# A sparse and a windowed attention layer on eight cores: the value products of the first attention are done for three or four banks of probabilities at once

## What was changed

The value steps of a tile's banks are put into groups: its first three banks, then four at a time, with a rest of three. A group's value steps are issued one after another, after the scores of the bank that is two further on than the group's last (VALUES_LAG); where that bank lies in the next unit they are issued there, and the groups left over at the very end come last. The probabilities have 8 buffers in place of 6. The ternary cut writes one of its two selections into its result buffer and the other over the magnitudes, so one pair of buffers is left out; its instructions keep their number and sizes.

```diff
+def value_groups():
+    out = []
+    for T in range(4):
+        mine = [k for k, b in enumerate(A_BANKS) if b[0] == T]
+        out.append(mine[0:3])
+        rest = mine[3:]
+        out += [rest[i:i + 4] for i in range(0, len(rest), 4)]
+    return out
+
+A_GROUPS = value_groups()
+VALUES_LAG = 2
...
-        NP = 6
+        NP = 8
...
+                def value_group(u, group):
+                    for k in group:
+                        if not (A_BANKS[k][1] == "f" and A_BANKS[k][2] % 2 == 0):
+                            values(u, k)
+
+                due_values = [(NBANK * u + group[-1] + VALUES_LAG, u, group) for u in range(UA) for group in A_GROUPS]
...
                         scores(u, k)
-                        if k >= 2 and not (A_BANKS[k - 2][1] == "f" and A_BANKS[k - 2][2] % 2 == 0):
-                            values(u, k - 2)
+                        for at, vu, group in due_values:
+                            if at == NBANK * u + k:
+                                value_group(vu, group)
...
-                    values(u, NBANK - 2)
-                    values(u, NBANK - 1)
+                for at, vu, group in due_values:
+                    if at >= NBANK * UA:
+                        value_group(vu, group)
...
-        self.raw, self.mags, self.negs = pair("raw"), pair("abs"), pair("neg")
+        self.raw, self.mags = pair("raw"), pair("abs")
...
-            nc.vector.tensor_scalar(mags[i][:], raw[i][:], thr[:, i:i + 1], mean[:, i:i + 1],
+            nc.vector.tensor_scalar(self.done[i], raw[i][:], thr[:, i:i + 1], mean[:, i:i + 1],
                                     ALU.is_gt, ALU.mult).then_inc(self.s_v, 1)
-            nc.vector.tensor_scalar(negs[i][:], raw[i][:], nthr[:, i:i + 1], mean[:, i:i + 1],
+            nc.vector.tensor_scalar(mags[i][:], raw[i][:], nthr[:, i:i + 1], mean[:, i:i + 1],
                                     ALU.is_lt, ALU.mult).then_inc(self.s_v, 1)
...
-            nc.vector.tensor_tensor(self.done[i], mags[i][:], negs[i][:], ALU.subtract).then_inc(self.s_v, 1)
+            nc.vector.tensor_tensor(self.done[i], self.done[i], mags[i][:], ALU.subtract).then_inc(self.s_v, 1)
```

More of the change, by code:

```diff
@@ L1377, in cut @@
     def cut(self, ve, total):
-        nc, mags, negs, raw, mean, thr, nthr = self.nc, self.mags, self.negs, self.raw, self.mean, self.thr, self.nthr
+        nc, mags, raw, mean, thr, nthr = self.nc, self.mags, self.raw, self.mean, self.thr, self.nthr
         def step(n, op):
```

## The program it belongs to

```python
# x: (4, 1024, 256); 32 heads, 8 key heads (units), 4 query heads (groups) in each, head size 8
def attn_a(x):                       # "first attention"
    qkv = x @ w_qkv
    ck, cv = compress(k), compress(v)            # one row for each block of 16 keys, and a memory row
    csim = where(cmask, q @ ck.T * SCALE, NEG)
    c_out = softmax(csim) @ cv                   # branch "c": compressed
    imp = softmax(csim[..., 1:].mean(axis=2))    # mean over the 4 groups
    sel_vals, sel_idx = top_k(imp, 8)            # 8 blocks of 16 keys, and the query's own block
    f_out = softmax(where(fmask, rq @ fk.T * SCALE, NEG)) @ fv      # branch "f": selected blocks
    s_out = softmax(where(smask, rq @ window_k.T * SCALE, NEG)) @ window_v   # branch "w": window of 64
    gates = sigmoid(x @ w_gate + b_gate)
    return (gates0 * c_out + gates1 * f_out + gates2 * s_out) @ w_out

def ternarize_weight(w):
    abs_mean = max(mean(abs(w)), 1e-5)
    thr = 0.7 * abs_mean
    return where(w > thr, 1, where(w < -thr, -1, 0)) * abs_mean

def ffn(x):
    return square(relu(x @ ternarize_weight(w_fc).T)) @ ternarize_weight(w_proj).T

x = x + attn_a(layernorm(x))
x = x + ffn(layernorm(x))
x = x + attn_b(layernorm(x))         # dense attention, 16 heads, distance bias
x = x + ffn(layernorm(x))
```

## Baseline

| what | value |
|---|---|
| time, median of 3 runs | 860.21 us (856.29 to 865.24) |
| profiled execution, span of its slowest core | 861.8 us (all cores: 844.9 to 861.8) |
| TensorE busy (matmul / weight loads) | 680.9 us (79%) / 347.4 us (40%) |
| VectorE busy | 505.5 us (59%) |
| ScalarE busy | 382.6 us (44%) |
| GpSimd busy | 86.6 us (10%) |
| mean granted TensorE clock, core 0 | 0.889 |
| exponentials of the first attention (line 1054) | 384, 596 ns each |
| value products of fine pairs (line 1008) | 1024 records, 406 ns each |

### Profiler output for the unedited kernel

How to read it: one execution, slowest core, us unless ns; L and a number is a source line. 1 busy time by engine, 2 the same in 40 slices (tenths; PEclk the granted TensorE clock), 3 DMA queues, 4 the chain that set the end, 5 groups by cost and what they waited for, 6 DMA issues and landing times. The chain is left out here.

```text
span 861.8 us, 19742 instructions; the slowest of 8 cores (844.9 to 861.8 us)
## 1 busy us (share of the span) xinstructions
PE 680.9 (79%) x6504; PEld 347.4 (40%) x6504; DVE 505.5 (59%) x1142; ACT 382.6 (44%) x712; POOL 86.6 (10%) x207
## 2 busy tenths in 40 slices
PE   3951462597998977989989999978957589998758
PEld 3421320343444423444444443336834344453246
DVE  3674684485876756668767676305453677674042
ACT  1241000264664645556656666852223026666611
POOL 0063000010110200201002011210100000000000
PEclk9975567798998989899999999989977679999989
DMA  7756285201311253013122000007001200300000
GB/s 170 169 158 145 75 182 88 56 2 46 54 39 27 39 147 50 16 47 54 44 34 48 6 3 3 2 19 166 1 0 54 70 29 2 85 1 3 1 0 25
DMA packets 28761, 46.56 MB, mean 54 GB/s; under 512 B 9977, under 2 KB 20569, under 8 KB 26489
## 3 DMA queue, kind: packets, MB, share of 16 engines
q1 hardware_dynamic: 27513, 40.26, 21.2%
q10 hardware_dynamic: 1088, 5.01, 2.6%
q0 software_dynamic: 64, 0.03, 0.1%
HBM read 34.82 MB, written 5.77 MB: 47 GB/s over the span
## 5 line engine op out<-in xcount | busy, mean ns | idle before, releaser
L1054 ACT ACTIVATE A_probs<-A_psum 128x512 f32<-128x512 f32 x384 | 222.7, 596 | 156.8 <-PE A_psum L969 87.3
L1137 DVE TENSOR_REDUCE A_max<-A_psum 128x1 f32<-128x512 f32 (+3 forms) x304 | 188.9, 655 | 65.4 <-PE A_psum L899 45.1
L894 PE MATMUL A_psum<-K,Q 128*128 128x512 bf16 (+3 forms) x384 | 111.9, 341 | 19.0 <-DVE A_max L1137 7.0
L969 PE MATMUL A_psum<-Q,K 128*128 128x512 bf16 x256 | 99.7, 394 | 1.0 <-ACT A_probs L1054 0.2
L2192 DVE TENSOR_REDUCE B_max<-B_psum 128x1 f32<-128x512 f32 x128 | 81.1, 684 | 24.0 <-PE B_psum L2040 23.0
L2174 ACT ACTIVATE B_probs<-B_psum 128x512 f32<-128x512 f32 x128 | 71.9, 596 | 45.4 <-PE B_psum L2040 44.6
L1008 PE MATMUL A_psum<-A_probs,Vf 128*32 128x256 f32 x1024 | 85.3, 406 | 0.0
L894 PEld LDWEIGHTS A_psum<-K,Q 128*128 128x128 bf16 x384 | 32.7, 98 | 80.8 <-issue 67.7
L863 PE MATMUL A_psum<-A_Kc,Qc 128*128 128x64 bf16 x256 | 16.6, 234 | 57.0 <-DMA Qc<-in_zero_rows 37.6
L2040 PE MATMUL B_psum<-B_Kb,B_Q 128*128 128x512 bf16 (+3 forms) x128 | 46.0, 360 | 13.9 <-PEq L1685 10.2
L1133 DVE TENSOR_REDUCE A_max<-A_psum 128x4 f32<-128x512 f32 x64 | 43.3, 686 | 18.3 <-PE A_psum L884 17.8
(11 more groups left out here) (275 smaller groups left out, 1063.6 us busy)
## 6 DMA issues: line engine op xcount, KB each, us to landing
Q<-qd SPq DMA_DIRECT2D x48, 128.0 KB
Q<-A_biasT SPq DMA_DIRECT2D x8, 512.0 KB, 4.5
qd<-p_split SPq DMA_DIRECT2D x4, 768.0 KB, 5.0
B_Dk<-in_b_dk SPq DMA_DIRECT2D x8, 384.0 KB
K<-kd SPq DMA_DIRECT2D x48, 48.0 KB
Qc<-qd SPq DMA_DIRECT2D x8, 192.0 KB
Qc<-in_qc_rows ACTq DMA_DIRECT2D x2, 640.0 KB, 12.4
Q<-in_zero_rows ACTq DMA_DIRECT2D x2, 640.0 KB, 14.1
```

The costliest lines, as they stand in the source:

```text
L894: last = nc.tensor.matmul(o[:, g, :], Q[p][:, 0, g0 + g, P * t:P * t + P], K[p][:, 0, PAD + lo:PAD + lo + n], start=(g == 0), stop=True, s ...
L969: last = nc.tensor.matmul(out, K[p][:, 0, PAD + P * kt:PAD + P * kt + P], Q[p][:, 0, 2 * gp:2 * gp + 2, 2 * P * T:2 * P * (T + 1)], start= ...
L1054: nc.scalar.activation(probs[:, k % NP, :], psum[:, SCORE_BANK + k % 2, :], ACT.Exp, scale=SCALE_A).then_inc(s_p, 1)
L1137: op = nc.vector.reduce_max(dst, src[:, 0:ng * n].rearrange("p (g k) -> p g k", g=ng), AX)
```

## Measured

Run time went up by 0.67%.

The changed kernel takes 860.66 us (median of 20 runs, 856.11 to 872.19), the kernel before in the same job 859.35 us (20 runs). The ratio is 1.0067, 95% interval 1.0037 to 1.0096: slower by 0.7%, where 838 us was forecast. The profiled execution took 866.43 us and shows a span of 864.9 us on its slowest core (852.5 to 864.9). Some executions have a lower granted clock on the cores of one half of the chip and take longer, so the ratios here are of executions without that.

What follows compares the result with a forecast made beforehand. The prediction took TensorE to bound the first attention; savings of 27 and 2 us less costs of 4 and 3 us gave 22 us, so 838 us, range 822 to 853, with 0.86 for faster by over 1%.

Steps and rivals of the forecast that it cites:

- That TensorE bounds the stage: First attention, 350 to 550 us: TensorE busy 46.9 to 49.1 of every 50 us, hardly waiting, so TensorE is the bound.
- The saving per visit to the value products: First attention's turns between full-width and value products: 0.20 us saved per joined visit, 136 visits less, 27 us.
- The saving by deferring a unit's last two value steps: At the unit's edge in the first attention: deferring the last two banks saves a wait of up to 0.8 us, 2 us.
- The price of lumps: First attention: VectorE's three-bank ring and the two score banks run full with values in lumps, costing 3 us.
- The way to the other side: First attention: ScalarE and VectorE idle through value groups, TensorE then waits, 45 us, ending at 883 us; slower by over 1%: 0.04.
- The load of query rows: First attention: released at a bank, needed nine banks later; five recurring waits, 17.1 us, grow 0.8 us each, costing 4 us.

## Looking back

### Why the prediction was wrong

The main cause: with the value products held back for three or four banks of probabilities, TensorE and ScalarE wait for each other in turn, and these waits give back what the joined value steps save, and more. This was measured by issuing each bank's value step by itself again ("single banks"), with everything else of the change kept. On one chip and with under 1 us of other standstills per core, the first attention's stage took 405.4 us with the groups and 397.9 us with single banks (cores 0 to 3 of both), and the times stand 1.4% apart (ratios to the kernel before of 1.0035 and 0.9897). The groups shortened the products' own pace (the shortest distances from product to product, summed over the stage) by 30.1 us and lengthened the waits ahead of scores by 26.2 us, those at the value steps by 7.8 us and those ahead of VectorE's products by 6.2 us.

- **That TensorE bounds the stage: right for the kernel before, wrong for the changed one.** Between 500 and 550 us, at full clock in both, TensorE was busy 48.8 of 50 us before and 45.0 after, without VectorE or ScalarE being full (27.2 and 33.2 us). No engine bounds there; the handing over between two of them does.
- **The saving per visit to the value products (0.20 us for 136 visits less, 27 us): right.** From the kernel before to the changed one the shortest distances between products fell by 30.3 us per core, and 4.8 us of that came back inside the longer groups, which leaves 25.5 us, 0.19 us a visit. By "TensorEngine Tiling (Array Packing)" of the Trainium skill, section Key Properties, a change of tiling mode drains TensorE, and the trace is in keeping with it: 0.57 us for a fine pair ahead of a full-width product, 0.46 us ahead of another value step. Between the groups and single banks on one chip the same two terms leave 22 us.
- **The saving by deferring a unit's last two value steps (2 us): right.** With single banks, the rest ahead of scores was 7.4 us with the deferral and 10.3 us without it.
- **The price of lumps (3 us for VectorE's ring of three banks and the two score banks, into which TensorE writes the scores, together): this step failed.** The waits ahead of scores rose from 10.0 to 34.8 us per core and those ahead of the products whose maxima VectorE takes from 2.7 to 9.6 us, 31.7 us together, ten times the 3 us, which had not been worked out from rows. It was right that with eight probability buffers ScalarE never waits for a group. But the work that ScalarE has during a group is what stands in the two score banks: it empties them in 1.09 us, while a group of two fine pairs holds TensorE for 1.00 us and new scores have to be made behind it. Between groups TensorE has no value step with which to pass the 0.60 us of each exponential. The larger part of the wait is ScalarE's: with exponentials of 512 and 256 columns in the changed kernel (0.60 and 0.38 us each) it was 34.8 and 18.9 us, and with 64 columns (0.22 us), in a variant with 202 more waits in TensorE's program, 10.8 us on cores 4 to 7. The VectorE part didn't follow them (9.6, 9.8 and 10.1 us).
- **The way to the other side (0.4 us of waiting for each of 112 groups, 45 us): the right mechanism, given too little weight.** The 31.7 us are 0.28 us for each of the 112 groups.
- **Where it hurts.** The last unit has no products of later units between its scores: it took 41.6 us with the groups and 36.6 us with single banks, 5.0 of the 7.5 us between them. In the other units part of the waits is filled, and the two kernels differ by 1.7 us less to 2.3 us more.
- **The load of query rows (4 us more): didn't come.** Its five recurring waits were 17.1 us before and 15.9 us after on core 0.
- **Not in the prediction: standstills behind late packets of instructions.** Each holds TensorE for 2 to 6 us, and the granted clock is at its lower level for some microseconds behind it. The changed kernel's trace has 8.3 us of them per core and that of the kernel before 4.1 us. They account for 4.2 of the 8.0 us that the stage grew by between these two traces, but not for the effect of the groups, which cost 7.5 us with under 1 us of standstills on either side. The same program had 8.3 us of them in one execution and almost none in another, so how much of the 0.7% they hold over all timed runs stays open.

Open as well: why single banks came out 1% faster than the kernel before (ratios 0.9908 and 0.9897 in two jobs), when the deferral over the unit's edge explains some 3 us of rest ahead of scores. The kernel without that deferral came out at 1.0052, with 8.6 us of standstills in its trace. The stage's start, 4 us earlier after than before in the traces of the changed kernel and the kernel before (155.3 against 159.3 us), varies by more than that between the cores of one trace.

### What to carry to other kernels

Before small products are gathered to save switches, ask what they covered. Here a value step between two scores was the time in which ScalarE caught up. More probability buffers don't help against this, as what runs empty is the score banks; whether more score banks would have, no run here shows. Two questions price a lump, in the stretch with the least other work. On the way in: how much work can be queued for the consumer (two exponentials, 1.09 us), and how long is the lump (1.00 us) with what it takes to make new work behind it? On the way back: how soon is the queue full again (0.6 us), and how long does the consumer take to free its first place (0.60 us for one exponential, from the moment that it gets its first scores)? Where a change shifts the program's instructions against bursts of loads, look at the "issue" rows of both traces before a difference of 1% is given a cause.

### What the runs showed of the hardware

- TensorE's instructions arrived in packets of 16,384 bytes, one for about 256 records of matmuls and weight loads. Around each of the 23 standstills of over 2 us from 165 us on in the traces of the kernel before and the changed one, a packet started 7 to 10 us after the 256th record since the last one. On core 0 these packets came due within 3 us of the start of a unit's loads (at 272.3 and 439.6 us in the changed kernel, with loads from 270 and 437 us on). Not every one that fell there was late: in another execution of the changed kernel, with loads from 268 us on, the packet started at 272.6 us, 258 records after the last one, and TensorE didn't stand still.
- Behind a standstill of 5.57 us, which began at 446.9 us, the granted clock was at the lower of its two levels from 451.4 to 458.2 us (0.64 and 0.68 as the means of 450 to 455 and 455 to 460 us), and products of 512 columns took 0.63 us instead of 0.38 us.
- The same program had these standstills on its cores in one execution (8.3 us per core in the changed kernel, 8.1 us with single banks) and hardly any in another (0.5 us on cores 0 to 3, and 0.3 us).
- An exponential of 128 partitions took 0.60 us with 512 columns, 0.38 us with 256 and 0.22 us with 64.
